# Reordering the prologue of a vision tower kernel: transfers, the first image group's convolution, and the folding of the class token's weights

**Trace summary.** How to read it: one execution, slowest core, us unless ns; L and a number is a source line. 1 busy time by engine, 2 the same in 40 slices (tenths; PEclk the granted TensorE clock), 3 DMA queues, 4 the chain that set the end, 5 groups by cost and what they waited for, 6 DMA issues and landing times.

```text
span 742.4 us, 15843 instructions
## 1 busy us (share of the span) xinstructions
PE 670.8 (90%) x5229; PEld 621.7 (84%) x5229; DVE 490.4 (66%) x1590; ACT 382.3 (52%) x793; POOL 294.0 (40%) x217
## 2 busy tenths in 40 slices
PE   2888899999999999999999999999998576189998
PEld 2778799999999999999999999999987455078877
DVE  3585676858677685868668586866776467851156
ACT  2354555555556555555655555565343454673443
POOL 2002644654546564453656445365300344340000
PEclk9799999999999999999999999999999998689999
DMA  9854072442516244251715335170022007400012
GB/s 251 246 163 126 1 205 69 134 124 75 156 42 198 55 143 118 80 143 55 198 39 158 101 97 137 61 198 9 1 74 56 21 16 209 132 1 1 0 48 81
DMA packets 56649, 74.67 MB, mean 101 GB/s; under 512 B 5203, under 2 KB 54055, under 8 KB 56615
## 3 DMA queue, kind: packets, MB, share of 16 engines
q1 hardware_dynamic: 55239, 72.80, 34.9%
q10 hardware_dynamic: 1376, 1.42, 0.7%
HBM read 69.34 MB, written 4.85 MB: 100 GB/s over the span
## 4 chain that ended last, share of the span: by engine, by line
PE 83%; DVE 10%; ACT 2%; DMA 2%; issue 1%; POOL 1%; ACTq 0%; DVEq 0%; POOLq 0%; SPq 0%
PE ps L824 30%; PE ps L983 9%; PE ps L1013 9%; PE ps L975 5%; PE ps L1262 4%; PE ps L865 3%; PE ps L889 2%; PE ps L1305 2%; PE ps L850 2%; PE ps L878 2%; PE ps L1274 2%; PE ps L1180 2%; PE ps L900 2%; PE ps L1286 1%; DMA w_conv<-in_conv_w 1%
## 5 line engine op out<-in xcount | busy, mean ns | idle before, releaser
L467 POOL TENSOR_TENSOR x_lo<-x_raw,x_hi 128x1512 fp32r<-128x1512 f32 (+1 forms) x43 | 149.9, 3486 | 264.9 <-DVE patch L1514 107.3
L824 PE MATMUL ps<-x_hi,w_hi 128*128 128x378 f32 (+1 forms) x564 | 177.7, 359 | 6.2 <-DVE x_hi L1368 3.3
L824 PE MATMUL ps<-x_lo,w_hi 128*128 128x378 f32 (+1 forms) x376 | 129.4, 344 | 0.0
L824 PE MATMUL ps<-x_hi,w_lo 128*128 128x378 f32 (+1 forms) x376 | 129.2, 344 | 0.0
L824 PEld LDWEIGHTS ps<-x_hi,w_hi 128*128 128x128 f32 x564 | 104.5, 192 | 8.5 <-DVE x_hi L1368 3.9
L1610 DVE BATCH_NORM_STATS2 stats<-tok 126x6 f32<-126x256 f32 x160 | 63.1, 420 | 50.5 <-ACT tok L619 50.5
L983 PE MATMUL ps<-qk,pe_t 128*126 128x112 f32 x640 | 82.4, 271 | 0.0
L1013 PE MATMUL ps<-spread,tok 126*128 126x112 f32 (+1 forms) x640 | 77.7, 276 | 2.8 <-DVE spread L1668 2.8
L1013 PEld LDWEIGHTS ps<-spread,tok 126*128 126x128 f32 x640 | 73.8, 192 | 5.8 <-DVE spread L1668 5.6
L983 PEld LDWEIGHTS ps<-qk,pe_t 128*126 128x126 f32 x640 | 76.7, 190 | 0.0
L563 ACT ACTIVATE pe_t<-ps 128x378 f32<-128x378 f32 (+1 forms) x96 | 46.2, 482 | 59.0 <-PE ps L824 59.0
(11 more groups left out here) (295 smaller groups left out, 1219.7 us busy)
## 6 DMA issues: line engine op xcount, KB each, us to landing
x_raw<-in_x SPq DMA_DIRECT2D x32, 756.0 KB
x_raw<-in_x SPq DMA_DIRECT2D x16, 792.0 KB
x_raw<-in_x SPq DMA_DIRECT2D x64, 94.5 KB
x_raw<-in_x SPq DMA_DIRECT2D x32, 112.2 KB
x_raw<-in_x SPq DMA_DIRECT2D x32, 99.0 KB
h_rows<-tower_rows SPq DMA_DIRECT2D x18, 127.0 KB
out_rows<-y_rows SPq DMA_DIRECT2D x18, 126.0 KB
tower_rows<-patch SPq DMA_DIRECT2D x16, 129.0 KB
```

The costliest lines, as they stand in the source:

```text
L467: pool.tensor_tensor(x_lo[:, 0:KFULL, c:c + n], x_raw[:, 0:KFULL, c:c + n], x_hi[:, 0:KFULL, c:c + n].bitcast(F32), ALU.subtract).then_inc ...
L824: mm = pe.matmul(ps[:, m, 0:w], wt[:, k, P * m:P * m + P], xt[:, k, c:c + w], start=(i == 0), stop=(i == NPR - 1))
```

**Starting point.**

| what | before |
|---|---|
| median of three runs | 747.77 us (743.91 to 748.78) |
| the profiled execution | 743.89 us, its span 742.4 us |
| PE busy | 670.8 us (90%) |
| DVE busy | 490.4 us (66%) |
| ACT busy | 382.3 us (52%) |
| chain that ended last | PE 83%, DVE 10%, ACT 2%, DMA 2% |

**Reference program.**

```python
# 128 images, 3 x 168 x 168; patches of 14 x 14, so 12 x 12 patches of 588 pixels, C = 256
pe = conv(pixel_values, conv_w, stride 14)
red = mean of each 3 x 3 window of patches          # 16 windows an image
q = _ln(red, la_ln_q_g, la_ln_q_b) @ la_wq
kv = _ln(win, la_ln_kv_g, la_ln_kv_b) @ la_wkv      # the 9 patches of each window
agg = softmax(q * scale . k) . v                    # 8 heads
local_out = red + agg @ la_proj_w + la_proj_b
gq = _ln(class_emb, ga_ln_q_g, ga_ln_q_b) @ ga_wq   # one class token, the same for all images
gkv = _ln(local_out, ga_ln_kv_g, ga_ln_kv_b) @ ga_wkv
cls_out = class_emb + softmax(gq * scale . gk) . gv @ ga_proj_w + ga_proj_b
h = [cls_tok, local_out @ mod_w + mod_b, cls_out]   # 18 rows an image
h = h + _L0_attn_ref(_layernorm(h))
h = h + _L0_ffn_ref(_layernorm(h), w_router, ...)   # 16 experts, 2 a row
```

**Patch.** In the prologue, SyncE now issues the local attention's weights (`col_vectors`, `wkv`, a gain row) after the three blocks of group 0, where ScalarE issued them at its start, and `load(1, 0)` ahead of the class token's weights. TensorE does the blocks of group 0 with only the local weights' folding between the second and the third; the class token's folding comes behind the transposed `red_hat` of group 0. On VectorE the class token's folding moves into `body(0)` behind the second token tile's statistics, and `class_norm` behind the scores; on ScalarE `shift_keys(1)` moves into `body(0)`. The number of operations stays. The diff leaves out the renumbered PSUM banks of the folding helpers and two renumbered waits.

```diff
--- before.py
+++ after.py
@@ -298,9 +298,9 @@
         DT = 10
 
         W_SPLIT = 5
-        KEYS_FOLDED = (3, 8)
-        PRE_SETUP = 9
-        SQ_DONE = 3 + 2 + 3 + 4 + 3
+        KEYS_FOLDED = (2 + 3, 2 + 3 + 2 + 3)
+        PRE_SETUP = 7
+        SQ_DONE = KEYS_FOLDED[1] + 2 + 3
         QHAT_DONE = SQ_DONE + 1 + 1 + NR + 3
         GQ_DONE = QHAT_DONE + HEADS
         SETUP_V = GQ_DONE + 2
@@ -372,10 +372,13 @@
 
             for j in range(NB):
                 load(0, j)
+            sp.dma_start(col_vectors[:, :, :], a["cols"]).then_inc(fold_in, 16)
+            weight(wkv, "la_wkv", fold_in)
+            row("la_ln_kv_g", fold_in)
+            load(1, 0)
             weight(gwkv, "ga_wkv", class_in)
             row("ga_ln_kv_g", class_in)
             weight(router, "w_router", class_in)
-            load(1, 0)
             weight(wq, "la_wq", late_in)
             weight(gwq, "ga_wq", late_in)
             for t, n in ((proj, "la_proj_w"), (mod_w, "mod_w"), (gproj, "ga_proj_w")):
@@ -611,6 +614,12 @@
                     act.activation(cls_agg[:, m, o:o + n], ps[:, 0 if lot == 0 else 7, P * m:P * m + n], ACT.Identity,
                                    bias=gv_bias[:, m:m + 1]).then_inc(cls_gathered, 1)
 
+            def shift_keys(b, f):
+                act.wait_ge(pre_v, KEYS_FOLDED[b])
+                for hc in range(2):
+                    act.activation(f[:, hc, :], f[:, hc, :], ACT.Identity, scale=SCALE, bias=key_shift[:, b, hc:hc + 1])\
+                        .then_inc(keys_shifted, 1)
+
             def body(g, slot, tail=True, nxt=True, split=True, moved=0):
                 if tail:
                     tail_a(g - 1)
@@ -622,6 +631,8 @@
                         split_hi_part(g + 1, 2, k + 1)
                     if not nxt and k == 0:
                         class_exp(0)
+                if not tail:
+                    shift_keys(1, gwk_fold)
                 if not nxt:
                     for k in range(4):
                         class_ctx_move(0, k)
@@ -668,37 +679,26 @@
                 if nxt:
                     front_keys(g + 1)
 
-            act.dma_start(col_vectors[:, :, :], a["cols"]).then_inc(fold_in, 16)
-            act.dma_start(wkv[:, :, :], mpn(a["la_wkv"])).then_inc(fold_in, 16)
-            act.dma_start(rows["la_ln_kv_g"][:, :],
-                          a["la_ln_kv_g"].rearrange("(o c) -> o c", o=1).broadcast_to([P, C])).then_inc(fold_in, 16)
             def scale_values(w, f, gn):
                 for m in range(2):
                     act.activation(f[:, m, :], w[:, m, C:2 * C], ACT.Copy, scale=cols[gn][:, m:m + 1])\
                         .then_inc(values_scaled, 1)
 
-            def shift_keys(b, f):
-                act.wait_ge(pre_v, KEYS_FOLDED[b])
-                for hc in range(2):
-                    act.activation(f[:, hc, :], f[:, hc, :], ACT.Identity, scale=SCALE, bias=key_shift[:, b, hc:hc + 1])\
-                        .then_inc(keys_shifted, 1)
-
             split_hi(0, 0)
-            act.wait_ge(fold_in, 48)
-            scale_values(wkv, wv_fold, "la_ln_kv_g")
             split_hi(0, 1)
             conv_move(0, 0, 0)
             conv_move(0, 0, 1)
+            split_hi(0, 2)
+            act.wait_ge(fold_in, 48)
+            scale_values(wkv, wv_fold, "la_ln_kv_g")
             shift_keys(0, wk_fold)
-            split_hi(0, 2)
-            act.wait_ge(class_in, 48)
-            scale_values(gwkv, gwv_fold, "ga_ln_kv_g")
             conv_move(0, 0, 2)
             conv_move(0, 0, 3)
             split_hi(1, 0)
             conv_move(0, 0, 4)
             conv_move(0, 0, 5)
-            shift_keys(1, gwk_fold)
+            act.wait_ge(class_in, 48)
+            scale_values(gwkv, gwv_fold, "ga_ln_kv_g")
             split_hi(1, 1)
             split_hi(1, 2)
             conv_move(1, 1, 0)
@@ -992,6 +992,11 @@
                     class_weigh(0)
                 conv(conv_c)
 
+                if first:
+                    pe.wait_ge(pre_v, SQ_DONE)
+                    for m in range(2):
+                        last = pe.matmul(ps[:, 7, 1:2], mean_ones[:, :], small[:, 4 + m:5 + m], start=(m == 0), stop=(m == 1))
+                    last.then_inc(pre, 1)
                 pe.wait_ge(dve_main, g * DM + SCORED)
                 pe.transpose(ps[0:TH, 6, 0:TT], score[0:TT, :, :], ident[0:TT, 0:TT]).then_inc(pe_main, 1)
                 conv(conv_d)
...
@@ -1116,35 +1121,26 @@
                     mm(m, w_hi, x_hi, KFULL + 1, stop=True).then_inc(conv_done, 1)
 
             conv_first()
+            conv_part(0, 2 * NPR, 2 * NPR)
             pe.wait_ge(masks_made, MASKS)
             pe.wait_ge(fold_in, 48)
-            turn_keys(0, wkv)
-            value_bias(0, wkv, "la_ln_kv_b")
-            for m in range(2):
-                last = pe.matmul(ps[:, 5, 0:1], mean_ones[:, :], cols["class_emb"][:, m:m + 1],
-                                 start=(m == 0), stop=(m == 1))
-            last.then_inc(pre, 1)
-            conv_part(0, 2 * NPR, 6)
+            turn_keys(5, wkv)
+            value_bias(ps[:, 4, 0:2], wkv, "la_ln_kv_b")
+            pe.wait_ge(values_scaled, 2)
+            value_means(2, wv_fold)
+            conv_part(0, 4 * NPR, 2 * NPR)
             pe.wait_ge(class_in, 48)
-            turn_keys(1, gwkv)
-            value_bias(1, gwkv, "ga_ln_kv_b")
-            for m in range(2):
-                last = pe.matmul(ps[:, 4, E:2 * E], mean_ones[:, :], router[:, m, :], start=(m == 0), stop=(m == 1))
-            last.then_inc(pre, 1)
-            pe.wait_ge(values_scaled, 2)
-            value_means(0, wv_fold)
-            conv_part(0, 2 * NPR + 6, 6)
-            pe.wait_ge(values_scaled, 4)
-            value_means(1, gwv_fold)
-            conv_part(0, 2 * NPR + 12, 3 * NPR - 18)
-            pe.wait_ge(pre_v, SQ_DONE)
-            for m in range(2):
-                last = pe.matmul(ps[:, 7, 1:2], mean_ones[:, :], small[:, 4 + m:5 + m], start=(m == 0), stop=(m == 1))
-            last.then_inc(pre, 1)
-            conv_part(0, 5 * NPR - 6, NPR + 6)
+            turn_keys(7, gwkv)
             turn_window_sums(0, 0)
             conv_part(1, 0, 24)
             turn_red_hat(0)
+            value_bias(ps[:, 6, C:C + 2], gwkv, "ga_ln_kv_b")
+            for m in range(2):
+                pe.matmul(ps[:, 6, C + 2:C + 3], mean_ones[:, :], cols["class_emb"][:, m:m + 1], start=(m == 0), stop=(m == 1))
+            for m in range(2):
+                pe.matmul(ps[:, 6, C + E:C + 2 * E], mean_ones[:, :], router[:, m, :], start=(m == 0), stop=(m == 1))
+            pe.wait_ge(values_scaled, 4)
+            value_means(6, gwv_fold)
             conv_part(1, 24, 6)
             pe.wait_ge(late_in, 16 * (5 + len(KEPT_ROWS)))
             queries(0)
...
             split_lo(0, 0)
             dve.wait_ge(masks_made, MASKS)
+            first(dve.tensor_copy(earlier_r[:, :], earlier[:, :]))
+            first(dve.tensor_copy(same_seq_r[:, :], same_seq[:, :]))
+            split_lo(0, 1)
+            window_sums(0, 0, 0)
+            window_sums(0, 0, 1)
+            split_lo(0, 2)
             dve.wait_ge(fold_in, 48)
             dve.wait_ge(pre, 1)
-            fold_keys(0, wk_fold, "la_ln_kv_g")
+            fold_keys(0, 5, wk_fold, "la_ln_kv_g")
             assert made == KEYS_FOLDED[0]
-            split_lo(0, 1)
-            split_lo(0, 2)
-            dve.wait_ge(class_in, 48)
-            dve.wait_ge(pre, 5)
-            center_values(0, wv_fold)
+            dve.wait_ge(pre, 2)
+            center_values(0, 2, wv_fold)
             first(dve.tensor_copy(v_bias[:, :], ps[:, 4, 0:2]))
-            dve.wait_ge(pre_v, made)
-            fold_keys(1, gwk_fold, "ga_ln_kv_g")
-            assert made == KEYS_FOLDED[1]
-            first(dve.tensor_copy(gv_bias[:, :], ps[:, 4, 2:4]))
-            first(dve.tensor_copy(earlier_r[:, :], earlier[:, :]))
-            first(dve.tensor_copy(same_seq_r[:, :], same_seq[:, :]))
-            first(dve.tensor_tensor(router[:, :, :], router[:, :, :],
-                                    ps[:, 4, E:2 * E].unsqueeze(1).broadcast_to([P, 2, E]), ALU.subtract))
-            dve.wait_ge(pre_v, made)
-            first(dve.tensor_copy(small[:, 0:1], ps[:, 5, 0:1]))
-            dve.wait_ge(pre_v, made)
-            first(dve.tensor_scalar(small[:, 2:4], cols["class_emb"][:, :], small[:, 0:1], None, ALU.subtract))
-            dve.wait_ge(pre_v, made)
-            first(dve.tensor_tensor(small[:, 4:6], small[:, 2:4], small[:, 2:4], ALU.mult))
-            assert made == SQ_DONE, made
-            dve.wait_ge(pre, 6)
-            center_values(1, gwv_fold)
-            for i in range(4):
-                window_sums(0, 0, i)
+            window_sums(0, 0, 2)
+            window_sums(0, 0, 3)
+
+            def class_weights_fold():
+
+                dve.wait_ge(class_in, 48)
+                dve.wait_ge(pre, 4)
+                fold_keys(1, 7, gwk_fold, "ga_ln_kv_g")
```

(43 more changed lines are left out.)

**Outcome.** The edit cost 0.84% of the run time.

The changed kernel takes 751.83 us (median of 7 runs, 751.32 to 753.79), the kernel before 747.28 us (7 runs, 743.05 to 748.78). The ratio is 1.0084 with a 95% interval of 1.0057 to 1.0112: slower by 0.8%. The profiled executions show 749.6 us of span against 742.4 us; the execution of before (743.89 us) is one of the shorter of its runs, so the 7.2 us between the spans is more than the 4.6 us between the medians. Where that time lies is read from the pair.

A forecast was written before the change was run, and what follows sets the result against it. Ahead of the first body, transfers and the order of work were taken as the bound, not TensorE. The sum -8.6 + 4.1 = -4.5 us took 747.8 to 743.3; a little for longer waits made 744 us, range 739 to 750.

The forecast's parts named there:

- a gain of 8.6 us ahead of the first body: Prologue: with group 0's three blocks in a row, the first body starts at about 52 us, 8.6 us earlier.
- a cost of 4.1 us: First body: the class token's fold (1.2 us left after idle gaps) and norm (2.9 us) together give back 4.1 us.
- the norm took 2.9 us: First body, between scores and softmax: the class token's norm adds 2.9 us, as VectorE has no gap and TensorE waits.
- a little for longer waits: Unsized allowance for longer waits, added to the sum of 743.3 us to reach the predicted 744 us.
- counter-case: Weights queued ahead delay group 1's later blocks, gain falls to 2 us, first body's longer wait lowers TensorE's clock: 752 us.
- the fold of 3.3 us: First body, second token tile's statistics: class token's fold takes 3.3 us, VectorE's idle gaps hide 2.1 us, 1.2 us remain.
- group 0's convolution end near 35 us: Prologue: with group 0's three blocks in a row, its convolution ends near 35 us, some 9 us earlier.
- the second block of group 1 land at 42: Prologue: no fewer bytes move, so this block lands near 42 us, as estimated for the kernel before too.
- its remainder made at 46.3: Prologue: group 1's second block is rounded by ScalarE at 44 us and its remainder made at 46.3, against 54.86 before.
- the body start 5.8 us behind that: End of prologue: remainder to the body's first transpose takes 5.8 us as before, so the body starts at about 52 us.

**Why the prediction was wrong.**

**Measured.** The change was forecast to bring 3.7 us, from 747.8 to 744 us, within 739 to 750; it cost 4.6 us at the median (751.83 against 747.28 us), 1.8 us outside the range.

**The main cause** of the slower time is the place of the class token's norm. It is a chain of small VectorE operations that the change put between the scores and the softmax of the first body (the attention of the first group of 8 images). Ahead of that body, the work that the change had made faster bought almost nothing, 0.35 us. With only the fold of the class token's weights taken out of the first body, the kernel took 752.29 us; with the norm taken out as well, 744.95 us, 7.3 us less and the time of the kernel before (ratio 0.9996, 0.9971 to 1.0021).

**Which steps failed.** The prediction added up a gain of 8.6 us ahead of the first body and a cost of 4.1 us in it. Read from the traces, the gain was 0.35 us, 8.25 us less than forecast, and the cost 8.5 us, 4.4 us more than forecast. The gain was the larger miss: with it as forecast, the sum with the measured cost would have been -8.6 + 8.5 = -0.1 us. Why each was missed follows, the cost first.

**The cost: "the norm took 2.9 us".** That is the term of the sum that the norm was given. The duration came from a stretch of the trace (36 to 44 us) in which GpSimd had done nothing. In its new place the norm stood beside GpSimd's split of group 2's first block, which is started by the same event, the finished scores. It took 6.4 us there (74.82 to 81.26): three operations of 0.16 us took 2.19, 0.93 and 0.87 us, and each ended within 0.02 us of one of GpSimd's instructions. When GpSimd's split was made to wait for the norm, the norm took 2.9 us and nothing in it was held. The collision is still not the whole cost: in that run the first body was 25.3 us long instead of 27.8, against 19.3 in the kernel before, and the kernel took 750.07 us. One softmax multiplication was held in the norm's stead (2.30 us), TensorE still waited 3.66 us, and the low clock still followed. The Trainium skill, page "SBUF — State Buffer", section "Who interferes with whom", says that VectorE and GpSimd share one pair of ports as an exclusive lock; this trace agrees, since the held operations do not slow down but end with the other engine's instruction. The profile before had a sign of it: the softmax multiplication, which follows the same event, took between 0.29 and 1.57 us over its 16 calls, with a median of 1.44 us; in the first body it ended 0.15 us behind an instruction of GpSimd.

**The term that was left out of the sum: what follows the wait.** TensorE stood for 7.63 us, where a wait of 1.69 us had been before. It stood there for a PSUM bank that ScalarE empties, in program order, behind the softmax's exponential; the bank's matmuls had ended at about 69.9 us, and ScalarE was idle for 10.20 us until the exponential at 81.81 us. Behind that wait, 11 matmuls of the convolution took 3.83 us where they had taken 2.19 us, at a granted clock of 0.50, the lower of its two levels, 1.2 GHz. The prediction added "a little for longer waits" and named the lower clock only in its counter-case. The Trainium skill, page "TensorE: Matmul & The Clock Gate", section "What's actually happening", says that the engine falls to half its clock when it has been idle; the row of this trace agrees, 0.50 behind the wait against 1.00 in the kernel before. In all the first body grew by 8.5 us, where 4.1 us had been forecast. The prediction's other term, the fold of 3.3 us of which VectorE's idle gaps would hide all but 1.2 us, was right in kind: the scores came 0.46 us later.

**The gain of 8.6 us ahead of the first body was 0.35 us.** The prediction had group 0's convolution end near 35 us, the second block of group 1 land at 42, its remainder made at 46.3, and the body start 5.8 us behind that. The first of these came close: the convolution ended at about 36.7 us instead of 44.1, TensorE's clock from 22 to 36 us was 1.00 instead of 0.63, the window sums of group 0 were transposed at 37.84 us instead of 47.52, and the remainder of group 1's second block was made at 49.04 us instead of 54.86. Two steps failed. The second block was rounded from 44.68 us, where its transfer was the last thing waited for, and not from 42, which cost 2.7 us. And the 5.8 us from the remainder to the body's first transpose became 60.35 - 49.04 = 11.3 us, because ScalarE works in program order: the move that frees TensorE's PSUM bank and the scaling for the queries stood behind the rounding of group 1's *third* block, which landed at 49.64 us. In the kernel before that order cost nothing: the third block was rounded from 48.35 us, and the matmuls whose result that move takes ended only at about 52 us. TensorE stood 6.11 us and then ran at the lower clock (ten matmuls in 2.67 us instead of 1.72). With those two pieces put ahead of the third block's rounding on ScalarE, the body started at 56.73 us and the kernel took 748.91 us; TensorE still stood 3.59 us there, and its ten matmuls behind the wait still took 2.75 us.

**The counter-case**, 752 us from later transfers and a lower clock, had the right time, in part by luck. It was right that the gain would shrink and that a longer wait would lower the clock. It left out the norm's collision with GpSimd (3.5 of the 6.4 us that the norm took), and it blamed the weights queued ahead of group 1's later blocks. The last block of group 1 was rounded 1.3 us later than before; with the order of transfers kept and the norm and the fold moved away (the block was then rounded from 50.23 us) the kernel was as fast as before, so that delay is not what made it slower; it did hold back the body's start, through ScalarE's order.

**What stays open.** What the two corrections, the norm out of the first body and the other order on ScalarE, bring together was not run. Nor was the obvious rival to moving the norm away: ScalarE emptying the PSUM bank ahead of the exponential, so that TensorE need not wait for the norm. Why the second block landed near 44.7 us and not at 42 was not shown either. The 1.0 us between the 8.2 us lost in the first body and the 7.2 us at the end of the span was not followed up; single runs of one kernel differ by up to 5.7 us.

**What to carry to other kernels.**

Work that moves takes its duration from the company it gets, not from the row where it stood: look at what GpSimd does in the new place, and above all at what the same event starts. "VectorE has slack here" holds for the stretch in which its consumer has other work; between scores and softmax a chain of 2.9 us cost 7.3 us. When a prologue is shortened, follow every in-order engine up to its next transfer: the engine that stands first at a late block holds all that is queued behind it, whether that needs the block or not. The same held inside the body, where a move that needed only finished matmuls stood behind an exponential that waited for the norm.

**What the runs showed that was not expected.**

- Only some operations were held. `TENSOR_TENSOR` and `SCALAR_TENSOR_TENSOR` on two SBUF operands waited for the end of GpSimd's instruction (2.19, 0.93, 0.87 us), while `TENSOR_SCALAR` operations before them in the same GpSimd instruction took 0.15 us each, and a `TENSOR_REDUCE` out of SBUF took its usual 0.53 us (at 78.60 us in the run with GpSimd's split moved).
- With GpSimd's split moved, it was again one operation that paid: 2.30 us in a softmax multiplication of 0.29 us.
- A norm moved into a stretch where VectorE had been idle for 9.87 us met another GpSimd split there (2.96 us for one operation) and took 7.2 us, but it was ready at the same moment as TensorE's results and so cost nothing that could be seen. The body's start 1.2 us later came from TensorE, which went on 0.7 us later and stayed longer at the lower clock.
